# The stores of y move from SyncE's queue to GpSimd's

## What was changed

In stage a the store of `yt` into `yops` is issued by GpSimd, in a loop of its own between its parts in stages w and u, and no longer by SyncE. Its wait (`s_yl`) and its semaphore (`s_yst`) are the same. SyncE keeps the loads of x and the stores of t in their order.

```diff
     def a_sync(e):
         for u in range(NU):
-            e.wait_ge(s_yl, 4 * (u + 1))
-            e.dma_start(out=yops.ap()[u].rearrange("s p h c n -> p s (h c n)"),
-                        in_=yt[u % 2].ap().rearrange("p (s m) -> p s m", s=8)
-                        ).then_inc(s_yst[u % 2], 16)
             if u + 2 < NU:
                 e.wait_ge(s_cq, u + 1)
...
+    def a_gpsimd(e):
+        for u in range(NU):
+            e.wait_ge(s_yl, 4 * (u + 1))
+            e.dma_start(out=yops.ap()[u].rearrange("s p h c n -> p s (h c n)"),
+                        in_=yt[u % 2].ap().rearrange("p (s m) -> p s m", s=8)
+                        ).then_inc(s_yst[u % 2], 16)
...
     def gpsimd_engine(e):
         w_gpsimd(e)
+        a_gpsimd(e)
         u_gpsimd(e)
```

## What the kernel has to compute

```python
x = x + attn(layernorm(x))      # q, k, v from Wq, Wk, Wv; out through Wo
#   scores = q k^T / 32;  masked = |scores| where causal;  softmax;  times v
x = x + ffn(layernorm(x))
#   r = sigmoid(xr Wr);  k = relu(xk Wk)^2;  out = r * (k Wv)
#   xr, xk: mixes of x and x shifted by one token
```

## Baseline

| what | value |
|---|---|
| time, three runs | median 3645.48 us (3481.22 to 3854.97) |
| the profiled execution's own time | 3480.39 us |
| its span, slowest core (of 3437.1 to 3478.9) | 3478.9 us |
| PE busy | 3262.4 us, 94% |
| VectorE, ScalarE, GpSimd busy | 44%, 30%, 13% |
| granted TensorE clock, per core | 0.962 to 0.971 |
| y stores, 4096 KB each, 8 of them | 19.2 us from issue to landing (median) |
| x loads, 512 KB each, 32 | 19.6 us (median) |
| t stores, 512 KB each, 32 | 3.6 us (median), 29.8 us at most |
| `fops` stores from GpSimd's queue, 1792 KB, 8 | 6.9 us (median) |
| GpSimd busy, 290 to 700 us of the span | 0.00 us |

### Profiler output for the unedited kernel

How to read it: one execution, slowest core, us unless ns; L and a number is a source line. 1 busy time by engine, 2 the same in 40 slices (tenths; PEclk the granted TensorE clock), 3 DMA queues, 4 the chain that set the end, 5 groups by cost and what they waited for, 6 DMA issues and landing times.

```text
span 3478.9 us, 42879 instructions; the slowest of 8 cores (3437.1 to 3478.9 us)
## 1 busy us (share of the span) xinstructions
PE 3262.4 (94%) x15754; PEld 1562.1 (45%) x15754; DVE 1523.4 (44%) x2316; ACT 1060.8 (30%) x1684; POOL 441.2 (13%) x241
## 2 busy tenths in 40 slices
PE   7987988899989999999999999999399998999999
PEld 3443444344445455444454444445144443444444
DVE  6565455211124235233362333334455535656665
ACT  3344344211222222212222122121465633333332
POOL 7410000012221012101130011012000000000000
PEclk9988789999999999999999999999599999999999
DMA  5353534665464224212232122122463344332321
GB/s 164 101 152 113 174 109 157 230 185 171 141 186 134 73 73 159 81 61 82 82 131 73 70 83 83 61 93 68 144 224 134 146 153 149 114 117 109 134 103 67
DMA packets 130221, 424.99 MB, mean 122 GB/s; under 512 B 10720, under 2 KB 10976, under 8 KB 124768
## 3 DMA queue, kind: packets, MB, share of 16 engines
q1 hardware_dynamic: 111392, 353.03, 31.2%
q0 software_dynamic: 18624, 69.21, 5.1%
HBM read 261.77 MB, written 160.43 MB: 121 GB/s over the span
## 4 chain that ended last, share of the span: by engine, by line
PE 80%; DMA 6%; DVE 4%; ACT 4%; issue 2%; SPq 1%; ACTq 1%; DVEq 1%; POOLq 1%; POOL 0%
PE ps L488 8%; PE ps L490 8%; PE ps L491 8%; PE ps L1146 6%; PE ps L1148 6%; PE ps L1147 6%; PE ps L1110 6%; PE ps L1111 6%; PE ps L1112 6%; DMA xin<-x 3%; PE ps L1445 3%; PE ps L1446 3%; PE ps L1447 3%; PE ps L1123 2%; PE ps L594 1%
## 5 line engine op out<-in xcount | busy, mean ns | idle before, releaser
L1110 PE MATMUL ps<-yk,tk 128*128 128x512 bf16 (+2 forms) x1216 | 423.2, 353 | 8.0 <-DMA tk<-tops 8.0
L1111 PE MATMUL ps<-yk,tk 128*128 128x512 bf16 (+2 forms) x1216 | 423.1, 353 | 0.0
L1112 PE MATMUL ps<-yk,tk 128*128 128x512 bf16 (+2 forms) x1216 | 422.1, 352 | 0.0
L1146 PE MATMUL ps<-uk,b_ph 128*128 128x512 bf16 x1056 | 402.1, 381 | 0.0
L1147 PE MATMUL ps<-uk,b_ph 128*128 128x512 bf16 x1056 | 401.9, 381 | 0.0
L1148 PE MATMUL ps<-uk,b_pl 128*128 128x512 bf16 x1056 | 401.9, 381 | 0.0
L1250 ACT ACTIVATE b_a<-ps,c_q 128x512 f32<-128x512 f32 (+3 forms) x144 | 93.8, 651 | 976.3 <-PE ps L1112 976.2
L1182 DVE TENSOR_SCALAR_CACHE_REDUCE b_js<-b_a,b_nm 128x512 f32<-128x512 f32 (+1 forms) x112 | 78.0, 696 | 427.8 <-ACT b_a L1250 424.8
L1220 DVE SCALAR_TENSOR_TENSOR b_o<-b_o,b_al,ps 128x512 f32<-128x512 f32 x224 | 165.9, 746 | 199.1 <-PE ps L1148 198.7
L594 PE MATMUL ps<-yt,mrow 128*128 128x512 bf16 x512 | 208.6, 407 | 9.4 <-DVE yt L658 9.4
L595 PE MATMUL ps<-yt,mrow 128*128 128x512 bf16 x512 | 207.9, 406 | 0.0
(11 more groups left out here) (173 smaller groups left out, 5372.9 us busy)
## 6 DMA issues: line engine op xcount, KB each, us to landing
yops<-yt SPq DMA_DIRECT2D x8, 4096.0 KB, 19.2
yl<-yops SPq DMA_DIRECT2D x56, 512.0 KB, 11.6
yk<-yops SPq DMA_DIRECT2D x56, 512.0 KB, 6.4
uk<-uops SPq DMA_DIRECT2D x56, 512.0 KB, 6.9
xin<-x SPq DMA_DIRECT2D x32, 512.0 KB, 19.6
tops<-tout SPq DMA_DIRECT2D x32, 512.0 KB, 3.6
uops<-uout SPq DMA_DIRECT2D x16, 1024.0 KB, 6.6
tk<-tops SPq DMA_DIRECT2D x16, 1024.0 KB, 11.7
```

What stands on the lines that cost most here:

```text
L1110: e.matmul(out, th, yh, start=cc == 0, stop=False, skip_group_check=True)
L1111: e.matmul(out, th, yl_, start=False, stop=False, skip_group_check=True)
L1112: t = e.matmul(out, tl, yh, start=False, stop=cc == 7, skip_group_check=True)
L1146: e.matmul(out, ph[:, ks], uh, start=kc == 0, stop=False)
```

## Forecast, written ahead of the run

The prediction took the loop through the x loads as the bound of each 61 us round; 31 us from the rounds plus 12 at the stage's end, 43 us, took 3481 to 3438 us, range 3400 to 3485.

## Measured

Change in run time: -0.98%.

The changed kernel takes 0.9902 of the time of the kernel before (95% interval 0.9873 to 0.9931): undisturbed executions took 3446.05 to 3452.99 us, beside 3481.22 and 3484.61 us before. Beside other experiments it gave 0.9910 (0.9875 to 0.9946) once more. The median of before at the head of this text, 3645.48 us, contains executions in which part of the chip ran slower and which the ratio leaves out; the forecast was made against 3481 us.

A forecast was written before the change was run, and what follows sets the result against it.

The forecast's parts named there:

- The bound is the loop through the loads of x.: Stage making y and t from x: each round of about 61 us is bound by the loop through the x loads.
- The gain comes from the earlier issue, 10.5 us for each store.: Stage making y and t: each 4.19 MB store of y starts about 10.5 us sooner, with no bytes added.
- The loads land 9 us sooner: Rounds of that stage: the store alone takes about 15.9 us at 264 GB/s, so x loads land 9 us sooner.
- That is worth 7 us in four rounds, 28 in all.: Rounds of that stage: sooner x loads, with TensorE capping their worth, save 7 us in each of four rounds.
- TensorE caps the gain at a round of some 55 us, less at full clock.: Rounds of that stage: TensorE is busy 55.17 of 61.00 us at clock 0.78, and would need less at 1.00.
- A store hardly held back gives 3 us.: One round of that stage, whose store of y was hardly held back before, saves 3 us.
- The end of the stage gives 12 us.: Stage end: the store of t waits 29.80 us behind gslot, y and yl; draining y earlier saves 12 us.
- 10 us of wait for each round's stores of t: Rival: sharing DMA engines, eight rounds each wait 10 us for tout, about 3560 us; slower by over 2% had chance 0.05.

## Looking back

### Why the prediction was half right

The main cause of the measured gain is that the loads of x no longer stand behind a whole 4 MB store of y. VectorE waited 42.3 us for them in stage a before and 21.8 us after (mean of the cores), the stage became 26.4 us shorter, and the mean core 27.8. This is shown by three runs: with the stores in GpSimd's queue but issued as late as before the kernel took 0.9927 of the time of before; with the stores in SyncE's queue but issued as early as y is written it took 0.9917; and with the stores in GpSimd's queue behind the loads of x, all bytes moved, 0.9771. Either part of the change gives most of the gain, they don't add (the change as a whole took 0.9902; the intervals of all three overlap), and both together leave the larger part of what is to be had: some 80 of 3481 us with the stores behind the loads, of which the change took 34.

Step by step:

- *The bound is the loop through the loads of x.* Right: taking all waits for these loads away took the rounds from some 59 to 46 us.
- *The gain comes from the earlier issue, 10.5 us for each store.* Only half the mechanism. The store did go out 9.9 us nearer to its data (0.64 us after the last write, for 10.5), but with that undone and only the queue changed most of the gain stayed. The queue was named in the forecast as a danger alone. The Trainium skill, in the page DMA: Bandwidth & Descriptors, section Queues, rings and completion order, says that each DMA engine takes turns between the queues that have work for it. With load and store issued together in two queues, the loads landed 5.3 to 14.2 us after their issues and the store after 23.9 us, which agrees.
- *The loads land 9 us sooner, since the store, some 16 us long, is nearly over when they start.* This is the step that failed. Counted from the moment at which SyncE turned to a round's transfers, the last load landed after 24.3 us before and after 19.1 us with the change, 5.2 us less (mean of the cores and of the four rounds from round 2 on; on core 5 in round 3 it was 25.7 and 20.2). In these rounds the store had a start of 9.5 us, but from its issue to the last landing it was 28.6 us where it had been 24.3: 4.3 us of the start were lost again. The forecast counted y and x alone, 6.29 MB at 264 GB/s. In fact two stores of t are now issued between the store of y and the loads, and the engines moved 7.8 MB in this stretch for 7.3 before, at 274 GB/s for 302 (means of the cores). By these figures the further bytes make some 1.8 us of the 4.3 and the lower rate the rest, an estimate. The store, put at some 16 us, landed 23.1 us after its issue on core 5, and from 4 to 12 us after the first load's issue the rate was 111 to 178 GB/s (shown at the end of this text). Also, the load whose landing at 369.41 stood for the last was the third of its round; the last landed at 370.70.
- *That is worth 7 us in four rounds, 28 in all.* It was 19.1 us (13.5 in rounds 2 to 4 and 5.6 in the next), 4.8 a round, about what the loads gained. From the last landing to TensorE's restart nothing changed: 11.6 us on core 5 before and after. On the four cores of one die the gain also met TensorE itself: rounds of 54.6 us without any idle at a granted clock of 0.81. The other cores kept 4.6 to 8.5 us of idle in each round, and their clock was low behind it: on core 5 the first matmuls after the idle took 0.43 us, later ones 0.22, which are the levels of 1.2 and 2.4 GHz (a window inside such an idle stretch of the kernel before has 0.50); the mean of most of their rounds was 0.94. Both kinds of core had rounds of nearly the same length.
- *TensorE caps the gain at a round of some 55 us, less at full clock.* Mis-sized. The 55.17 us of work in a round of 61.00 were read on a core with a granted clock of 0.78 in that stretch. A round needs 45.8 us at 1.00 (2.4 GHz); with the waits for the loads gone all cores had 0.98 to 1.00 in rounds 2 to 4. So 55 us was no floor of the work, and what the loads cost was idle time and clock together.
- *A store hardly held back gives 3 us.* Right: 2.4 us up to the loads of round 1, and 0.4 in it.
- *The end of the stage gives 12 us.* It gave 4.7, though the store of t on the chain took 19.52 us for 29.80. The loads for the next stage (gslot and yl, 11.0 MB by the issues, 7 x 1024 KB and 7 x 512 KB) still stand ahead of it in SyncE's queue. With only this store moved the ratio was 0.999.
- *Against it: 10 us of wait for each round's stores of t.* Didn't come. They land later (7.0 us for 3.6 in the median), but on the slowest core only one wait for them is left, 19.8 us at the end of the stage, where there were two, 8.3 us in the first round and 23.5 us at the end.

The sum was 43 us. By the mean core it was 2.8 + 19.1 + 4.7, 26.6 us with rounding, in stage a; the slowest core, which is the metric, gained 33.0, as the slow cores of before gained more than the fast (spans from 3437.1 to 3478.9, now 3424.1 to 3445.9). The ratio makes 34 of 3481 us. That the measured time came as near to the forecast as it did is in part luck: no term of the sum stood for this difference between the cores.

What stays open: what brings the stretches at 0.81. In the changed kernel they held rounds 3 and 4 whole, 109 us and more, on the four cores of one die; in a second profile of the same kernel they did so on cores 0 and 1 alone. Before, cores 0, 1, 6 and 7 had rounds with a mean of 0.76 to 0.78. The Trainium skill, in TensorE: Matmul & The Clock Gate, section Part 1: The HAM clock gate, tells of a limit at 13/16 of the clock that takes a whole die once three of its cores run dense matmuls. The level agrees (0.81 in the windows). That a whole die has it agrees with the changed kernel's first profile, but not with its second and not with that of before; and in the kernel with the stores behind the loads, the densest of all, two cores had it in round 1 and none after.

### What to carry to other kernels

Before a transfer is given another queue or another place in the order, ask what waits for the transfers next to it. What helped here is to keep a long store with slack out of the way of a short load without any: another queue does it, an earlier issue does it, and making the store wait until the load has landed does it best. Price a head start with every transfer that then falls into it, and not by the rate of the stretch of before: here the store was issued 9.5 us ahead, and 4.3 of them were lost to two small stores and a lower rate. And an engine without idle is at its floor only if its clock is full.

### What the hardware showed that was not expected

Loads of x that follow a 4 MB store start slowly, though the DMA engines are busy the whole time. Windows of 2 us on core 5 of the changed kernel (the last two figures are the DMA share and GB/s); the store began at 386.93, the loads at 395.23:

```profile
397.00:399.00 2.00, 2.00 (x11) 0.94 (x10) 0.38 (x1) 2.00 (x2) 0.00 (x0) 1.00 1.09 330
399.00:401.00 2.00, 2.00 (x11) 0.89 (x10) 1.91 (x1) 0.10 (x1) 0.00 (x0) 1.00 1.08 178
401.00:403.00 2.00, 2.00 (x13) 1.15 (x11) 0.00 (x0) 0.16 (x1) 0.00 (x0) 1.00 1.07 121
403.00:405.00 2.00, 2.00 (x14) 1.16 (x13) 0.25 (x1) 1.92 (x3) 0.00 (x0) 1.00 1.06 111
405.00:407.00 2.00, 2.00 (x11) 0.94 (x10) 0.97 (x1) 0.62 (x2) 0.00 (x0) 1.00 0.93 158
407.00:409.00 2.00, 2.00 (x11) 0.89 (x10) 0.00 (x0) 0.11 (x1) 0.00 (x0) 1.00 1.04 287
```

The rate falls from 330 to 111 GB/s and comes back some 8 us later. With the store in the loads' own queue the same is seen: 178 GB/s at 411 to 413 us before the change, and 115 GB/s, 5 us behind the first load's issue, in the kernel that issues the store early from SyncE's queue. With load and store issued together in two queues the lowest window of the overlap was 236 GB/s:

```profile
403.00:405.00 2.00, 2.00 (x11) 0.92 (x9) 1.36 (x7) 0.30 (x1) 0.00 (x0) 1.00 1.06 242
405.00:407.00 2.00, 2.00 (x15) 1.38 (x14) 1.72 (x5) 1.74 (x2) 0.00 (x0) 1.00 1.00 236
```

What does it, reads behind a pile of writes or all cores doing the same at once, was not tested. The other surprise is how much of the time of a round came back through the clock: without waits the granted clock went from a mean of 0.87 in rounds 1 to 4 before the change to 0.99.
